# Weight waits one product ahead, quarter-array gather, reordered first products, X blocks and codebook steps, and a shifted start of the score visits

## What was changed

The gather is written as 32 matmuls of 32 columns, each on a quarter of the array, and eight more such matmuls whose result isn't used follow; 7 `warm_up` matmuls come after them in place of 13. In stage 0 the products go 6, 5, 7, the last mix, 4, 3, and then 1 and 2 of stage 1. DVE and ACT take their splits and blocks of the start in another order, `code_steps` comes behind the fourth `x_blocks`, and `code_scales` is in two parts. From the third stage on, the wait for a product's weights stands ahead of the last matmul of the product before it. `b12` has four buffers.

```diff
--- before.py
+++ after.py
@@ -150,7 +150,7 @@
         x_in = {c: t[:, k * 2048:(k + 1) * 2048].rearrange("p (t f) -> p t f", t=TC)
                 for c, t, k in ((0, qk, 0), (2, qk, 1), (1, accr, 0), (3, accr, 1))}
 
-        b12 = (sqst[:, 0, :], snap[:, 2, :])
+        b12 = (sqst[:, 0, :], snap[:, 2, :], sqst[:, 0, :], qk[:, 3584:4096])
         tt = ({j: sqst[:, j, :] for j in (1, 2, 3, 4)},
               {j: qreg[:, 1536 + j * 512:2048 + j * 512] for j in (1, 2, 3, 4)})
 
@@ -539,9 +539,17 @@
             pe.wait_ge(ld_cond, 32)
             pe.wait_ge(onehot_done, 1)
             for m in range(C // NB):
-                ins = pe.matmul(bank[0][:, m * B:(m + 1) * B], cw[:, m * P:(m + 1) * P], onehot, start=True, stop=True)
+                for q in range(NB):
+                    ins = pe.matmul(bank[0][q * C:(q + 1) * C, m * B:(m + 1) * B], cw[:, (NB * m + q) * C:(NB * m + q + 1) * C],
+                                    onehot, start=True, stop=True)
             ins.then_inc(mix_raw, 1)
-            warm_up(13)
+            for i in range(8):
+                q = i % NB
+                pe.matmul(bank[7][q * C:(q + 1) * C, 0:B], cw[:, i * C:(i + 1) * C], onehot, start=True, stop=True)
+            warm_up(7)
 
             def mix(g):
 
@@ -567,6 +575,8 @@
                     for kt in range(2):
                         for lo, xpart in ((0, xs_hi), (0, xs_lo), (1, xs_hi)):
                             col = wa_cols(j, h) + lo * WA_LO[j] + kt * P
+                            if k == 5:
+                                weights_ahead(s, j)
                             ins = pe.matmul(dst[:, :], wa[:, col:col + P], xpart[:, j - 1, kt, n * CH:(n + 1) * CH],
                                             start=(first and k == 0), stop=(k == 5), skip_group_check=True)
                             k += 1
@@ -576,19 +586,35 @@
                         for kt in range(2):
                             for xpart, lo in ((xs_hi, 0), (xs_hi, 1), (xs_lo, 0)):
                                 col = (WV_LO if lo else WV)[j] + kt * 256
+                                if k == 11:
+                                    weights_ahead(s, j)
                                 ins = pe.matmul(dst[:, tp * 256:(tp + 1) * 256], xpart[:, j - 1, kt, t * P:(t + 1) * P],
                                                 wv[:, col:col + 256], start=(first and k == 0), stop=(k == 11),
                                                 skip_group_check=True)
                                 k += 1
                 ins.then_inc(p_done[j], 1)
 
-            def weights(s, j):
+            def weights_ready(s, j):
 
                 if s < N_QK:
                     if s % 2 == 0 and j != 2 and j != 5:
                         pe.wait_ge(w_lo[j], s // 2 + 1)
                 elif s % 4 == 0:
                     pe.wait_ge(v_lo[j], quad(s) + 1)
+            def first_weights(s):
+                return s < 2 or N_QK <= s < N_QK + 4
+            def weights(s, j):
+                if first_weights(s):
+                    weights_ready(s, j)
+            def weights_ahead(s, j):
+                s, j = {6: (s, 5), 5: (s + 1, 1), 1: (s - 1, 7), 7: (s + 1, 2), 2: (s - 1, 4), 4: (s, 3), 3: (s + 1, 6)}[j]
+                if s < N_ST and not first_weights(s):
+                    weights_ready(s, j)
 
             def p1(s):
                 weights(s, 1)
@@ -687,19 +713,20 @@
             p1(0)
             p2(0)
             for s in range(N_QK):
+                p6(s)
+                p5(s)
                 if s == 0:
-                    p5(s)
-                    p6(s)
+                    p7(s)
                     mix(3)
-                    p7(s)
+                    p4(s)
+                    p3(s)
                     p1(s + 1)
-                else:
-                    p6(s)
-                    p5(s)
-                    p1(s + 1)
-                    p7(s)
-                    if s % 2 == 0:
-                        scores(s // 2 - 1)
+                    p2(s + 1)
+                    continue
+                p1(s + 1)
+                p7(s)
+                if s % 2 == 0:
+                    scores(s // 2 - 1)
                 p2(s + 1)
                 if s in (3, 4):
                     pe.wait_ge(ld_quant[0], 48)
@@ -935,7 +962,7 @@
                 act.wait_ge(mixed, 4 * g + 2)
                 if g >= 2:
                     act.wait_ge(x_dve, 7 * (g - 2) + 4)
-                act.activation(b12[g % 2], mix_bank(g, 1)[:, :], ACT.Copy).then_inc(x_act, 1)
+                act.activation(b12[g], mix_bank(g, 1)[:, :], ACT.Copy).then_inc(x_act, 1)
                 act.wait_ge(mixed, 4 * g + 3)
                 act.activation(xs_hi[:, 2, kt, cols], mix_bank(g, 2)[:, :], ACT.Copy).then_inc(x_act, 1)
                 act.wait_ge(mixed, 4 * g + 4)
@@ -1002,20 +1029,20 @@
             x_differences(0)
             x_blocks(1)
             split_qk(6, 0)
+            split_qk(7, 0)
             x_differences(1)
+            keep_a1(0)
             x_blocks(2)
-            split_qk(7, 0)
+            keep_a2(0)
             split_qk(4, 0)
-            keep_a1(0)
+            split_qk(3, 0)
             x_differences(2)
-            split_qk(3, 0)
+            keep_a3(0)
+            x_blocks(3)
+            x_differences(3)
             act.wait_ge(vec_ready, 1)
             for s in range(N_QK):
-                if s == 0:
-                    keep_a2(0)
-                    x_blocks(3)
-                    x_differences(3)
-                else:
+                if s >= 1:
                     keep_a2(s)
                     last_q(s - 1)
                     gain("q_hi", s - 1, gq_hi)
@@ -1027,13 +1054,16 @@
                     split_qk(6, h + 1)
                 elif s % 2 == 0 and s >= 2:
                     split_qk(3, h)
-                keep_a3(s)
+                if s >= 1:
+                    keep_a3(s)
                 if s % 2 == 1 and h + 1 < H:
                     split_qk(7, h + 1)
                 if s == N_QK - 1:
                     split_v(5, 0)
                     split_v(6, 0)
                 keep_a1(s + 1)
+                if s == 0:
+                    split_qk(1, 1)
                 act.wait_ge(c22_done, s + 1)
                 square(sq_k_hi(s), 1, s % 2 + 2, blk["k_hi", s % 2], None)
                 if s % 2 == 0 and s >= 2 and h + 1 < H:
@@ -1044,7 +1074,6 @@
                 square(sq_k_lo(s), 1, s % 2, bank_a(s)[:, :], vec[:, h, 1:2])
                 if s == 0:
                     split_qk(4, 1)
-                    split_qk(1, 1)
                 elif s % 2 == 1:
                     if h + 2 < H:
                         split_qk(4, h + 2)
@@ -1321,10 +1350,10 @@
                 ins.then_inc(chain, 1)
                 dve.wait_ge(chain, chained[0])
 
+            dve.wait_ge(iota_done, 1)
+            link(dve.tensor_copy(row_f, row_i[:, :]))
             dve.wait_ge(ld_cond, 32)
-            dve.wait_ge(iota_done, 1)
             link(dve.tensor_copy(idx_f, idx_i[:, :]))
-            link(dve.tensor_copy(row_f, row_i[:, :]))
             dve.tensor_scalar(onehot, idx_f, row_f, None, ALU.is_equal).then_inc(onehot_done, 1)
             def low_qk(g, h):
                 col, n, src = {1: (0, 512, 0), 6: (1024, 512, 1024), 7: (2048, 256, 1536), 3: (2560, 256, 1792),
@@ -1362,20 +1391,24 @@
                     link(dve.tensor_tensor(mid, mid, high, ALU.min))
                     s //= 2
 
-            def code_scales():
+            def code_scales(part):
+                if part == 1:
+                    for coef in TAYLOR[4:]:
+                        link(dve.scalar_tensor_tensor(out=ep[:, :], in0=ep[:, :], scalar=coef, in1=er[:, :], op0=ALU.add, op1=ALU.mult))
+                    link(dve.tensor_scalar(ep[:, :], ep[:, :], 1.0, None, ALU.add))
+                    link(dve.tensor_scalar(ek[:, :], ek[:, :], 127.0, 8388608.0, ALU.add, ALU.mult))
+                    link(dve.tensor_copy(e2i[:, :], ek[:, :]))
+                    link(dve.tensor_tensor(gscale[:, :], ep[:, :], e2i[:, :].bitcast(F32), ALU.mult))
+                    link(dve.reciprocal(grec[:, :], gscale[:, :]))
+                    return
                 link(dve.tensor_scalar(sl[:, :], sl[:, :], 88.0, -87.0, ALU.min, ALU.max))
...
                 link(dve.tensor_scalar(ep[:, :], er[:, :], TAYLOR[0], None, ALU.mult))
-                for coef in TAYLOR[1:]:
+                for coef in TAYLOR[1:4]:
                     link(dve.scalar_tensor_tensor(out=ep[:, :], in0=ep[:, :], scalar=coef, in1=er[:, :], op0=ALU.add, op1=ALU.mult))
-                link(dve.tensor_scalar(ep[:, :], ep[:, :], 1.0, None, ALU.add))
-                link(dve.tensor_scalar(ek[:, :], ek[:, :], 127.0, 8388608.0, ALU.add, ALU.mult))
-                link(dve.tensor_copy(e2i[:, :], ek[:, :]))
-                link(dve.tensor_tensor(gscale[:, :], ep[:, :], e2i[:, :].bitcast(F32), ALU.mult))
-                link(dve.reciprocal(grec[:, :], gscale[:, :]))
 
```

(30 more changed lines are left out.)

## The program it belongs to

```python
def cond(x, condition, weights):                 # x (64, 32, 512), weights (16, 32, 32)
    W = weights[condition]                       # one 32x32 matrix per batch
    return jnp.einsum('bct,bcd->bdt', x, W)

def attn(h, Wq, bq, Wk, bk, Wv, bv, Wo, bo, gq, gk):   # 512 -> 32 heads x 128 = 4096 -> 512
    q, k, v = h @ Wq + bq, h @ Wk + bk, h @ Wv + bv
    q, k = rms_norm(q, gq), rms_norm(k, gk)      # over all 4096 columns
    # per batch and head: softmax(q k^T / sqrt(128)) v, with 32 tokens per batch
    ...
    return out @ Wo + bo

def cond2(x, weight, scale_log, codebook, lora_A, lora_B):
    # weight + low-rank delta, divided by group scales, snapped to 64 codebook levels
    ...
    return x @ w_eff.T

def ffn(x, A, B, Wr, br):                        # 8 rank-16 experts with softmax routing
    ...

x = x + attn(cond(x, itok_B_0_15, L0_cond_weights), ...)
x = x + ffn(cond2(x, ...), ...)
```

## The kernel as it stood

| what | value |
|---|---|
| measured time, median of 3 runs | 1494.36 us (1491.22 to 1494.54) |
| profiled execution: its time, its span | 1492.13 us, 1490.2 us |
| TensorE matmul busy | 1477.2 us, 99% of the span |
| weight load, DVE, ACT, POOL busy | 1270.1, 1081.6, 728.1, 747.4 us |
| mean granted TensorE clock | 0.998 |
| TensorE's share of the chain that ended last | 95% |
| 84 matmuls between two score visits, by the chain | 19.29 us mostly, 19.45 to 19.47 us in every third head, 22.01 us once, behind a gap at 372.94 us |
| the six small codebook steps of `code_scales` that the profile shows in one row at 63.20 us | 2.31 us |

### Profiler output for the unedited kernel

How to read it: one execution, slowest core, us unless ns; L and a number is a source line. 1 busy time by engine, 2 the same in 40 slices (tenths; PEclk the granted TensorE clock), 3 DMA queues, 4 the chain that set the end, 5 groups by cost and what they waited for, 6 DMA issues and landing times.

```text
span 1490.2 us, 37196 instructions
## 1 busy us (share of the span) xinstructions
PE 1477.2 (99%) x15653; PEld 1270.1 (85%) x15653; DVE 1081.6 (73%) x1495; ACT 728.1 (49%) x1329; POOL 747.4 (50%) x531
## 2 busy tenths in 40 slices
PE   9999999999999999999999999999999999999999
PEld 8778888878788888888999999999888878878877
DVE  7678778677686877874498888898677666667663
ACT  6666676666667667676333333344443222222221
POOL 6468777777677777786344444463443112112100
PEclk9999999999999999999999999999999999999999
DMA  3110111101111111101444344346474244244230
GB/s 147 58 44 30 36 44 44 44 30 37 44 32 40 37 44 44 42 31 39 148 143 135 123 140 135 132 160 212 158 234 127 84 133 128 75 139 129 72 115 29
DMA packets 105911, 134.74 MB, mean 90 GB/s; under 512 B 6016, under 2 KB 88064, under 8 KB 105232
## 3 DMA queue, kind: packets, MB, share of 16 engines
q1 hardware_dynamic: 105280, 132.23, 27.0%
q10 hardware_dynamic: 464, 0.13, 0.0%
HBM read 86.20 MB, written 46.14 MB: 89 GB/s over the span
## 4 chain that ended last, share of the span: by engine, by line
PE 95%; DVE 2%; issue 0%; ACT 0%
PE bank L570 41%; PE bank L782 24%; PE bank L579 20%; PE bank L739 4%; PE bank L666 3%; PE bank L838 1%; PE bank L810 1%; DVE accr L1431 1%; DVE qreg L1430 1%; PE bank L560 0%; PE bank L796 0%; PE bank L822 0%; DVE ep L1373 0%; PE bank L831 0%; DVE sqst L1490 0%
## 5 line engine op out<-in xcount | busy, mean ns | idle before, releaser
L570 PE MATMUL bank<-xs_hi,wa 128*128 128x512 f32 x1792 | 566.5, 394 | 4.7 <-issue 1.3
L1245 POOL TENSOR_TENSOR accr<-accr,sqst 128x512 f32<-128x512 f32 x248 | 348.7, 1416 | 170.7 <-ACT sqst L986 120.8
L570 PEld LDWEIGHTS bank<-xs_hi,wa 128*128 128x128 f32 x1792 | 337.6, 188 | 79.2 <-issue 6.4
L570 PE MATMUL bank<-xs_lo,wa 128*128 128x512 f32 x896 | 350.0, 391 | 0.0
L579 PE MATMUL bank<-wv,xs_hi 128*128 128x256 f32 x1792 | 323.4, 283 | 1.1 <-DVE vo L1477 0.9
L782 PE MATMUL bank<-ot,wo_main 128*128 128x512 f32 x1344 | 319.3, 394 | 0.0
L782 PEld LDWEIGHTS bank<-ot,wo_main 128*128 128x128 f32 x1344 | 249.6, 188 | 55.2 <-issue 2.9
L579 PEld LDWEIGHTS bank<-wv,xs_hi 128*128 128x128 f32 x1792 | 279.6, 192 | 3.4 <-issue 3.0
L579 PE MATMUL bank<-wv,xs_lo 128*128 128x256 f32 x896 | 253.5, 283 | 0.0
L1333 DVE TENSOR_TENSOR wa<-wraw,wa 128x256 fp32r<-128x256 f32 (+1 forms) x160 | 156.4, 979 | 108.9 <-ACT wa L897 107.3
L1080 ACT ACTIVATE ot<-bank,vec 128x256 fp32r<-128x256 f32 x256 | 100.2, 475 | 244.8 <-PE bank L782 147.2
(11 more groups left out here) (191 smaller groups left out, 1726.9 us busy)
## 6 DMA issues: line engine op xcount, KB each, us to landing
sqst<-v_spill SPq DMA_DIRECT2D x62, 512.0 KB, 5.2
wraw<-in_wqk SPq DMA_DIRECT2D x32, 512.0 KB, 3.5
v_spill<-vo SPq DMA_DIRECT2D x64, 256.0 KB, 2.3
v_spill<-sqst SPq DMA_DIRECT2D x64, 256.0 KB, 2.2
score_spill<-sqst SPq DMA_DIRECT2D x32, 256.0 KB, 2.0
wraw<-in_wv SPq DMA_DIRECT2D x16, 512.0 KB, 4.9
wraw<-score_spill SPq DMA_DIRECT2D x16, 512.0 KB, 4.1
accr<-in_wo SPq DMA_DIRECT2D x16, 512.0 KB, 5.8
```

Source lines behind the costliest of these rows:

```text
L570: ins = pe.matmul(dst[:, :], wa[:, col:col + P], xpart[:, j - 1, kt, n * CH:(n + 1) * CH], start=(first and k == 0), stop=(k == 5), skip_g ...
L1245: pool.tensor_tensor(a, a, sq_slot(count), ALU.add).then_inc(acc_done, 1)
```

## On the chip

New time over old: 0.9955, so close to no change.

The changed kernel takes 1486.59 us (median of 5 runs, 1485.02 to 1487.02); the kernel before took 1491.97 us over five runs (1491.22 to 1494.54). The ratio is 0.9955, with a 95% interval of 0.9942 to 0.9968. The profiled execution took 1486.83 us, with a span of 1485.0 us against 1490.2 us before.

A forecast was written before the change was run, and what follows sets the result against it. The prediction took TensorE to set the time nearly everywhere. Its terms, 4.2 + 1.5 + 1.2 + 1 + 1 = 8.9 us less, gave 1485.5 us, with a range of 1480 to 1491 us.

The forecast's parts named there:

- the start: Stage 0: the mix starts about 4.2 us sooner, and the new product order saves 1.5 of 2.2 us of waits for ACT.
- the split of the scales: Code scales: splitting them takes away TensorE's wait for a weight split behind them, 1.2 us.
- the shorter third heads: Score visits: their shift can remove the 0.16 us by which every third head is longer, 1 us in all.
- the gaps: Score visits: the 2.7 us gap and the slower head behind it may vanish or move, counted as 1 us.
- The waits for weights ahead give nothing: Between products: no gain seen, as matmuls already follow each other at 0.23 us across products.
- The first step: Start of the kernel: shorter gather and fewer warm-ups let the mix start about 4.2 us sooner than 13.14 us.

## Afterwards

### Why the time came inside the range, and why three terms of the sum were wrong

The forecast was 1485.5 us, 8.9 us less, and 5.4 us less was measured. The time lies in the range, but the terms do not hold. By the two profiles the start gave 0.9 us of the 5.7 forecast, the split of the scales 1.4 of 1.2, the shorter third heads 0.6 of 1, and the gaps 6.7 of 1; then 4.6 us that no term named were lost. These make 5.0 of the 5.2 us between the spans. That the sum came within 1.1 us of the measured time is luck: errors of both signs met.

**The main cause of the gain is the end of two instruction gaps, forecast as 1 us and worth nearly 7 us.** In the profile before, TensorE stood still for 1.26 us at 311 us and for 2.73 us at 373 us, with nothing to wait for. Behind the second the granted clock fell to half, 0.50 from 375 to 380 us, and the next 84 matmuls took 22.01 us instead of 19.29. Together that is 1.26 + 2.73 + 2.72 = 6.7 us, and the chains of the two kernels show a lead that grows from 2.6 to 9.55 us just there. Instructions come in blocks of 256 (124 instruction transfers of 16 KiB for 31737 instructions of TensorE). One score visit is 256 instructions in 1.23 us, where the same count of long matmuls takes about 29 us (128 times 0.227 us). So a visit that runs through nearly one whole block can be done before the next block is there. All gaps inside or right behind a visit, in every kernel, stood at the same place modulo 256, and each ended 2.3 to 2.7 us after the first packet of an instruction transfer. Taking the eight unused matmuls out of the changed kernel, 32 instructions, moved every third visit onto that place: nine gaps, 15.9 us in all, four half-clock stretches, and 1506.85 us. What starts a transfer sooner or later was not found: of visits that begin between places 215 and 233, those of the changed kernel had no gap, and two of the kernel with everything but the waits ahead had gaps of 0.25 and 0.6 us. The Trainium skill, "Runtime: NRT & Kernel Launch", section "Instruction fetch mechanics", says that an engine's instructions are refilled in 16 KiB blocks of 256 and that crossing a boundary is "mostly hidden". The trace agrees on the block (2.03 MB in 124 transfers); on the cost the measurement decides: here it is hidden under long matmuls and not under 256 instructions in 1.23 us.

**"The waits for weights ahead give nothing" was wrong.** Their time across products is indeed nothing, since heads without a gap take the same with and without them to 0.1 us, but they take five instructions out of each head, 426 instead of 431. Three heads become 1278 instructions, two short of five blocks, and the visits nearly keep their places where they had drifted by 13 every three heads. Put alone into the kernel before they gave 1488.95 us against 1492.44 us for the kernel before beside it. With everything else changed but not these waits, the kernel took 1487.03 us, the time of the whole change, though five gaps came, 2.5 us in all. That is because it was spared the loss near 988 us told below. From the second score visit to the last, ahead of that loss, the kernel before took 622.8 us, with the waits ahead alone 618.4, with everything but them 618.6, and with both 615.3. There each part is worth a good 4 us and both together 7.5 us, nearly their sum.

**The start, forecast as 4.2 + 1.5 = 5.7 us, gave 0.9 us.** The first step came as forecast: the mix started at 8.52 us instead of 13.14. Part of that is TensorE's faster pace in that execution: in three other runs with the same start of TensorE's stream the mix began at 9.3 us, and the old gather alone took 3.65 us in one profile and 2.05 us in another. But the step from an earlier mix to an earlier end of the start failed. With the old gather and eleven warm-ups the mix started at 11.04 us, 2.5 us later than in the changed kernel, and the first score visit came at the same 57.1 us. The 0.9 us are themselves not sure: the first visit came at 57.99 us before and at 57.34 us with the waits ahead alone, which leave the start as it was, and with the changed start at 56.6 to 57.1 us. It failed first at the blocks of ScalarE and VectorE, which were to start as much sooner as the mix. VectorE's first block started at 12.67 us instead of 14.99, only 2.3 us sooner, since ScalarE, which feeds it, stood for 3.6 us until the vectors had landed at 12 us. And TensorE waits more later: 1.2 and 0.75 us for VectorE's differences, 1.6 us for GpSimd's low parts, 0.7 us for ScalarE and 1.0 us for VectorE's weight split, against 1.0 and 1.2 us before. VectorE was busy for 31.10 of the 31.55 us from 12.60 to 44.15 us, and from 30.27 us on it is the chain:

```profile
37.26 0.60 DVE qreg L1444
...
39.51 1.23 DVE step L1381
...
40.77 0.67 DVE thr_t L1382
...
42.86 1.25 DVE wa L1362
...
44.15 12.94 PE bank L580 x55
```

The rows in the middle are the codebook steps. Before, they ran at 11 to 14 us, when VectorE had nothing else; now they stand between 38 and 42 us on the path. I took them as free because they no longer stood ahead of the blocks. They fill some 4 us of the chain. What they cost there is not shown, as no run put them back. How much of the start each engine holds was not separated: loading the first weights and the vectors sooner brought ScalarE's first block at 10.56 us instead of 12.04, but moved the first visit to 58.8 us, as x came later.

**The split of the scales was right.** The wait of 1.2 us for the weight split behind it is gone, and the lead grows from 0.9 to 2.3 us between the first and the second visit, where 1.2 us was forecast. The third-head term of 1 us was smaller: the long head is 19.36 us instead of 19.45, some 0.1 us every third head, and the lead grows by 0.3 us from the second visit to that at 306 us and by another 0.3 us from 398 to 976 us.

**A loss that was not forecast: 4.6 us near 988 us.** In the changed kernel GpSimd's two scalings of scores ran back to back, and VectorE's two-input addition beside them took 3.28 us instead of 1.22. TensorE waited 2.9 us instead of 0.9, its clock then fell to 0.55 on average from 990 to 995 us, and the 216 matmuls behind the wait took 28.85 us instead of 26.14. Holding the second scaling until VectorE had made its block, and nothing else, gave 1482.77 us against 1486.59. What differs here from the kernel before is the landing of the second scores: it held GpSimd up for 0.6 us there and not at all here. Why it came sooner against GpSimd's work was not followed. The Trainium skill, "SBUF — State Buffer", section "SBUF: two separate sides", says that a VectorE instruction with two SBUF inputs and a GpSimd instruction that reads SBUF exclude each other, and the one that starts first holds the ports for its whole length. The trace agrees: the same addition took 1.22 us in GpSimd's pause and 3.28 us when there was none.

### What to carry to other kernels

Where a burst of tiny matmuls as long as a fetch block (here 256 instructions in 1.23 us) recurs, count the instructions of the engine between bursts modulo the fetch block, and look for gaps marked "issue" inside them: a few unused instructions, or a few waits fewer, can move or end them, and can as easily bring them. Judge a change of order in such a kernel only together with the count it leaves. A head start for one engine is worth nothing where another is busy without a break behind it, and work moved out of an engine's idle time may land on the path.

### What was not expected of the hardware

- TensorE went on 2.3 to 2.7 us after the first packet of a late instruction block, in every trace with such a gap; gaps were 0.25 to 2.7 us.
- A standstill of 2.7 to 2.9 us at full clock brought a half clock worth another 2.7 us in two profiles, at 373 us before and at 988 us in the changed kernel. But the same 2.9 us wait of the value stages cost less in three others: the 216 matmuls behind it took 28.85 us in the changed kernel, 27.66 us without the unused matmuls, and 26.17 us, with no half clock, both with the old gather and with the weights loaded first. Of the nine gaps of 1.2 to 2.2 us, four brought one. So the size of a gap alone does not say whether the clock falls.
- The gather of eight full-array matmuls took 3.65 us in one profile and 2.05 us in another: the first microseconds differ from run to run in TensorE's pace, though the granted clock is given as 1.00 up to 7.5 us in both.
